# A transformer block on one core: top-2 experts chosen in three groups of batches, and the V product in two visits

**Profiler page.** One profiled execution on the slowest core, in us unless ns is written; L12 is line 12 of the kernel. 1 busy time (PEld: TensorE's weight loads), 2 busy tenths in 40 slices (PEclk: granted clock), 3 DMA queues, 4 the chain that ended last, 5 costly groups with the idle time before them and its releaser, 6 DMA issues.

```text
span 468.8 us, 9364 instructions
## 1 busy us (share of the span) xinstructions
PE 431.4 (92%) x3137; PEld 237.5 (51%) x3137; DVE 358.0 (76%) x1024; ACT 285.2 (61%) x553; POOL 243.2 (52%) x388
## 2 busy tenths in 40 slices
PE   6989899999987799999998999999899999999987
PEld 2534445454443334555454456746374655566545
DVE  5888988668589868997998769676978767677735
ACT  1435777668673446766775678466746465566583
POOL 6113554334441458777878336583928384555700
PEclk9899999999996769999999899999989999999999
DMA  7352763612231323484455237554636572633367
GB/s 219 110 134 51 205 176 90 198 57 76 73 97 63 115 69 101 136 213 140 123 158 154 64 101 196 141 114 128 145 112 121 159 171 77 145 86 87 72 165 222
DMA packets 63593, 59.34 MB, mean 127 GB/s; under 512 B 10370, under 2 KB 52022, under 8 KB 63546
## 3 DMA queue, kind: packets, MB, share of 16 engines
q1 hardware_dynamic: 55696, 54.99, 41.1%
q0 software_dynamic: 6656, 3.38, 5.7%
q10 hardware_dynamic: 1194, 0.38, 0.4%
HBM read 34.57 MB, written 26.90 MB: 131 GB/s over the span
## 4 chain that ended last, share of the span: by engine, by line
PE 63%; DVE 17%; ACT 9%; issue 8%; POOL 1%; DMA 1%; ACTq 0%; POOLq 0%; DVEq 0%
PE bank L1300 15%; PE bank L1281 10%; PE bank L1347 6%; PE bank L1252 6%; PE bank L1212 5%; DVE bank L632 4%; PE bank L1256 3%; PE bank L1339 3%; PE bank L1234 3%; ACT probs L1121 2%; PE bank L1261 2%; DVE rmax L634 2%; ACT rope L1030 1%; ACT rope L1031 1%; PE bank L1219 1%
## 5 line engine op out<-in xcount | busy, mean ns | idle before, releaser
L1121 ACT ACTIVATE probs<-bank 128x512 f32<-128x512 f32 x320 | 183.4, 603 | 118.9 <-PE bank L1281 91.3
L632 DVE CUSTOM_DVE_ANT_0 bank<-bank,wide_mask 128x512 f32<-128x512 f32 (+1 forms) x256 | 157.3, 639 | 68.9 <-PE bank L1252 67.9
L944 POOL TENSOR_SCALAR_AFFINE_SELECT probs<-probs 128x256 f32<-128x256 f32 (+1 forms) x220 | 89.3, 508 | 139.6 <-ACT probs L1121 138.6
L1281 PE MATMUL bank<-Q,K 74*128 74x512 bf16 (+3 forms) x512 | 124.8, 306 | 5.6 <-ACT probs L1121 4.3
L1252 PE MATMUL bank<-K,Q 72*128 72x512 bf16 (+1 forms) x256 | 91.0, 361 | 6.4 <-DVE rmax L632 3.1
L1300 PE MATMUL bank<-probs,vaug 128*32 128x512 f32 (+1 forms) x992 | 77.4, 455 | 3.4 <-DVE rope L583 2.5
L1281 PEld LDWEIGHTS bank<-Q,K 74*128 74x128 bf16 x512 | 47.2, 100 | 62.4 <-issue 26.7
L914 POOL DMA_INDIRECT slot_rows<-xrow,slot x64 | 65.4, 1021 | 19.0 <-issue 17.8
L634 DVE TENSOR_REDUCE rmax<-bank 128x2 f32<-128x512 f32 (+1 forms) x96 | 64.6, 688 | 9.3 <-PE bank L1261 8.9
L931 POOL DMA_INDIRECT ffn_rows<-eo,back x32 | 50.8, 1589 | 10.7 <-issue 10.7
L1300 PEld LDWEIGHTS bank<-probs,vaug 128*32 128x32 f32 x992 | 30.0, 113 | 50.6 <-issue 39.1
(11 more groups left out here) (159 smaller groups left out, 506.6 us busy)
## 6 DMA issues: line engine op xcount, KB each, us to landing
Q<-q_dram SPq DMA_DIRECT2D x31, 288.0 KB
K<-k_dram SPq DMA_DIRECT2D x93, 96.0 KB
o_dram<-osb SPq DMA_DIRECT2D x28, 256.0 KB
q_dram<-parts SPq DMA_DIRECT2D x8, 384.0 KB
k_dram<-parts SPq DMA_DIRECT2D x24, 128.0 KB
ffn_rows<-w2s SPq DMA_DIRECT2D x9, 256.0 KB, 3.6
slot_rows<-w2s SPq DMA_DIRECT2D x8, 264.0 KB, 4.2
dsp<-slot_rows SPq DMA_DIRECT2D x8, 264.0 KB, 3.8
```

Of the source, the lines that this page charges most:

```text
L632: v.tensor_tensor_reduce(cells, cells, wide_mask[:, S - keys:S], 1.0, -BIG, ALU.add, ALU.max, found).then_inc(s["rowmax_done"], 1)
L944: p.affine_select(out=tile, in_=tile, compare_op=ALU.is_ge, fill=0.0, base=0, pattern=[[0, tiles], [1, P]], channel_multiplier=-1).then_in ...
L1121: a.activation(probs[:, j % 2, u * 512:(u + 1) * 512], b_banks[n][:], ACT.Exp, scale=SCALE).then_inc(s["exp_done"], 1)
L1281: ins = t.matmul(b_banks[n][:, c:c + w], K[0:BROWS, j, h, kt * P:(kt + 1) * P], Q[0:BROWS, j, h, kt * P:S], start=(i == 0 or not masked), ...
```

**Old kernel.**

- median of 3 runs: 470.33 us (468.51 to 470.53)
- profiled execution, its own time: 470.58 us
- its span: 468.8 us
- TensorE busy: 431.4 us, 92%
- VectorE busy: 358.0 us, 76%
- ACT busy: 285.2 us, 61%
- GpSimd busy: 243.2 us, 52%
- TensorE's clock, mean: 0.967

**Reference program.**

```python
# B=8 batches, S=512 tokens, C=128 channels, 16 heads of 8; E=8 experts, top K=2, capacity 512, hidden 512
xn = layernorm(x)
# attention
q, k = rope(xn @ Wq), rope(xn @ Wk);  v = xn @ Wv
attn = softmax(causal(q @ k.T / sqrt(8)));  a = (attn @ v) @ Wo
# mixture of experts
logits = relu(xn @ rw1 + rb1) @ rw2 + rb2
vals, ids = top_k(logits, 2);  p = softmax(vals)
pos = place of each token in its expert's list (tokens in order; those past 512 are dropped)
disp[ids, pos] += xn
y = (relu(disp @ ew1 + eb1) @ ew2 + eb2)[ids, pos] * p, summed over the two experts
out = x + a + y
```

**Modification.** The choice of the best two experts, which ran over all eight batches in units 58 to 63, runs in three groups: batches 0 to 3 in units 22 to 24, batches 4 and 5 in units 40 to 42, batches 6 and 7 in units 58 to 60. What follows it (exp of the gap, counts, places, slots) comes three units earlier, and the scatters run from unit 71 to 149 instead of 74 to 151. In quads 4 to 30 the V product's key tiles 0 and 1 are taken in unit 8 and tiles 2 and 3 in unit 9; quads 1 to 3 and the last keep one visit.

```diff
-    TURN_MAX, PROJECT, WEIGH, EVICT_O = 2, 4, 8, 9
+    GROUPS = [(0, 4), (4, 6), (6, 8)]
+    GROUP_AT = [ROUTER_AT[last - 1] + KEEP + 1 for _, last in GROUPS]
+    TURN_MAX, PROJECT, EVICT_O = 2, 4, 9
-    SCATTER_FROM, SCATTER_TO = ROUTED + 17, EXPERT_AT[0] - 16
+    SCATTER_FROM, SCATTER_TO = ROUTED + 14, EXPERT_AT[0] - 18
+    def weigh_at(g, kt):
+        if g == QUADS * B - 1:
+            return 6
+        return (8, 8, 9, 9)[kt] if g in range(QUADS, QUADS * B - 1) else 8
...
-            def best_of(k):
+            def group_of(i):
+                first, last = GROUPS[i]
+                return slice(first * TS, last * TS), slice(first * TS * E, last * TS * E), (last - first) * TS
+            def best_of(k, i):
+                tiles, cols, many = group_of(i)
                 if k == 0:
-                    dve.wait_ge(s["lg_kept"], B)
+                    dve.wait_ge(s["lg_kept"], GROUPS[i][1])
                 cur = (logits, others)[k]
-                step(v.tensor_reduce(top[k][:], grid(cur[:]), AXX, ALU.max))
-                step(v.tensor_tensor(grid(equal[:]), grid(cur[:]), wide(top[k][:], NT), ALU.is_equal))
+                step(v.tensor_reduce(top[k][:, tiles], grid(cur[:, cols]), AXX, ALU.max))
+                step(v.tensor_tensor(grid(equal[:, cols]), grid(cur[:, cols]), wide(top[k][:, tiles], many), ALU.is_equal))
...
             def routing(n):
+                for i, start in enumerate(GROUP_AT):
+                    if n == start:
+                        best_of(0, i)
+                        rank_best(0, i)
+                    if n == start + 1:
+                        mark_best(0, i)
+                        best_of(1, i)
+                    if n == start + 2:
+                        rank_best(1, i)
+                        mark_best(1, i)
                 for k in range(2):
-                    if n == ROUTED + 1 + 3 * k:
-                        best_of(k)
-                    if n == ROUTED + 2 + 3 * k:
-                        rank_best(k)
-                    if n == ROUTED + 3 + 3 * k:
-                        mark_best(k)
-                    if n == ROUTED + 8 + k:
+                    if n == ROUTED + 5 + k:
                         route_weights(k)
...
-                    pe.wait_ge(s["picked_ready"], 1)
+                    pe.wait_ge(s["picked_ready"], len(GROUPS))
...
-                        if u == (6 if last and j == 3 else WEIGH) and g > 0:
+                        if u == weigh_at(g, 0) and g > 0:
...
-                            for kt in range(TS):
+                        for kt in range(TS):
+                            if g > 0 and u == weigh_at(g, kt):
                                 weigh_v(*earlier((b, j)), kt)
```

More of the change, by code:

```diff
@@ L511, in keep_logits @@
                                 ALU.add).then_inc(s["lg_kept"], 1)
-            def best_of(k):
+            def group_of(i):
[3 more added lines that the diff above has]
+                tiles, cols, many = group_of(i)
                 if k == 0:
-                    dve.wait_ge(s["route_loaded"], 16 * 4)
-                    dve.wait_ge(s["lg_kept"], B)
+                    if i == 0:
+                        dve.wait_ge(s["route_loaded"], 16 * 4)
+                    dve.wait_ge(s["lg_kept"], GROUPS[i][1])
@@ new lines, in best_of, with rank_best, mark_best @@
+                step(v.tensor_tensor(grid(equal[:, cols]), grid(cur[:, cols]), wide(top[k][:, tiles], many), ALU.is_equal))
+            def rank_best(k, i):
+                tiles, cols, many = group_of(i)
+                step(v.tensor_tensor(grid(ranked[:, cols]), grid(equal[:, cols]), per_expert(erow[:, 0:E], many), ALU.mult))
+                step(v.tensor_reduce(top[2][:, tiles], grid(ranked[:, cols]), AXX, ALU.max))
+            def mark_best(k, i):
+                tiles, cols, many = group_of(i)
+                step(v.tensor_tensor(grid(hot[k][:, cols]), grid(ranked[:, cols]), wide(top[2][:, tiles], many), ALU.is_equal))
@@ L531, in mark_best @@
                 if k == 0:
-                    step(v.scalar_tensor_tensor(out=others[:], in0=hot[0][:], scalar=-BIG, in1=logits[:], op0=ALU.mult, op1=ALU.add))
+                    step(v.scalar_tensor_tensor(out=others[:, cols], in0=hot[0][:, cols], scalar=-BIG, in1=logits[:, cols], op0=ALU.mult, op1=ALU.add))
                 else:
-                    v.tensor_tensor(gap[:], top[1][:], top[0][:], ALU.subtract).then_inc(s["gap_ready"], 1)
-                    v.tensor_tensor(picked[:], hot[0][:], hot[1][:], ALU.add).then_inc(s["picked_ready"], 1)
+                    v.tensor_tensor(gap[:, tiles], top[1][:, tiles], top[0][:, tiles], ALU.subtract).then_inc(s["gap_ready"], 1)
@@ L537, in route_weights @@
+                    v.tensor_tensor(picked[:, cols], hot[0][:, cols], hot[1][:, cols], ALU.add).then_inc(s["picked_ready"], 1)
             def route_weights(half):
@@ L731, in routing @@
             def routing(n):
-                for k in range(2):
-                    if n == ROUTED + 1 + 3 * k:
-                        best_of(k)
-                    if n == ROUTED + 2 + 3 * k:
-                        rank_best(k)
-                    if n == ROUTED + 3 + 3 * k:
-                        mark_best(k)
-                    if n == ROUTED + 8 + k:
+                for i, start in enumerate(GROUP_AT):
[8 more added lines that the diff above has]
+                        mark_best(1, i)
+                for k in range(2):
+                    if n == ROUTED + 5 + k:
                         route_weights(k)
-                    if n == ROUTED + 10 + k:
+                    if n == ROUTED + 7 + k:
                         sum_places(k)
-                    if n == ROUTED + 13 + 3 * k:
+                    if n == ROUTED + 10 + 3 * k:
                         route_ranks(k)
-                    if n == ROUTED + 14 + 3 * k:
+                    if n == ROUTED + 11 + 3 * k:
                         route_firsts(k)
-                    if n == ROUTED + 15 + 3 * k:
+                    if n == ROUTED + 12 + 3 * k:
                         route_slots(k)
-                if n == ROUTED + 12:
+                if n == ROUTED + 9:
                     route_places()
@@ L1078, in routing @@
             def routing(n):
-                if n == ROUTED + 7:
-                    act.wait_ge(s["gap_ready"], 1)
+                if n == ROUTED + 4:
+                    act.wait_ge(s["gap_ready"], len(GROUPS))
                     a.activation(small[0][:], gap[:], ACT.Exp).then_inc(s["gap_exp"], 1)
@@ L1084, in routing @@
                     a.copy(xrow[:, :, TOKEN], small[7][:]).then_inc(s["rows_ready"], 16)
-                if n == ROUTED + 9:
+                if n == ROUTED + 6:
                     act.wait_ge(s["counts_ready"], 1)
@@ L1373, in side @@
                         sum_logits(r)
-                if n == ROUTED + 8:
+                if n == ROUTED + 5:
                     pe.wait_ge(s["route_loaded"], 16 * 4)
-                    pe.wait_ge(s["picked_ready"], 1)
+                    pe.wait_ge(s["picked_ready"], len(GROUPS))
                     t.matmul(bank_proj[:, 0:NT * E], tri, picked[:], start=True, stop=True)
```

**Outcome.** Faster: a run takes 1.2% less time than it did.

The changed kernel takes 464.96 us, the median of 4 executions (462.70 to 465.58), beside 470.43 for the kernel before (4 executions, 468.51 to 471.03). The ratio is 0.9882, with an interval of 0.9837 to 0.9926. Measured once more on another occasion it was 464.76 us (462.49 to 465.65), ratio 0.9871, 0.9810 to 0.9932. Ratios here leave out executions more than 1.5% above the fastest of their kernel (half of them in the kernel with fill for TensorE, at most two elsewhere), so one can differ from the quotient of two medians.

A forecast was written before the change was run, and what follows sets the result against it. TensorE was taken as the limit for most of the span, VectorE where the experts are chosen. The terms -2.5 - 2 + 1 - 1.5 summed to -5 us, so 465.3 us; range 458 to 471.

The forecast's parts named there:

- The stretch of the choice: Where experts are chosen, VectorE sets the pace; shorter steps give back 2.5 us idle TensorE, about 2 us low clock.
- Later routing steps three units earlier: Routing after the choice: starting its later steps three units sooner gains 1 us.
- The first group: Near 50 to 65 us, where VectorE is busy 13.94 of 15: its added 3.6 us of VectorE lose about 1 us.
- The second group: At about 105 us, VectorE 60 to 80% busy: its added 2.8 us of VectorE cost near nothing.
- The V product in two visits: Breaks up the 2.36 us visit that idles ACT; TensorE isn't waiting then, so about 0.5 us gained at most.

The follow-up runs named there:

- the kernel with fill for TensorE: The kernel before with 17 extra, unused bf16 matmuls on TensorE in each of quads 6 and 7: 470.98 us, ratio 0.9966.

**Why the prediction was right or wrong.**

The total came out (465.3 us forecast, 464.96 measured), in part by luck: its main term holds, but three smaller ones were off, in opposite directions.

- **The stretch of the choice, 4.5 us expected (2.5 of idle TensorE, 2 of low clock): right in kind and about right in size.** The forecast was that VectorE bounds TensorE where the experts are chosen, and that shorter steps give back idle TensorE and some of the low clock behind it. Between units 60 and 80 the profile has 36.00 us before and 31.26 after, 29.57 in a second trace; the granted clock went from 0.72 to 0.84 and 0.88. The proof is the step length: with V in one visit and the last group's steps widened to all eight batches again the stretch was 34.86 us at clock 0.71, beside 28.76 at 0.88 with the short steps. How the gain divides between VectorE's length and the clock is open: extra matmuls put on TensorE there in the kernel before raised the clock from 0.72 to 0.82, but they were work themselves, and the stretch took 37.66 us.
- **Later routing steps three units earlier, 1 us expected: not borne out.** With the choice's last steps over all batches, the stretch was 34.86 us with the later steps early and 34.75 us with them in their old units.
- **The first group, 1 us expected near 50 to 65 us: wrong place, too small.** Its steps, in units 22 to 24, run from 81 to 87 us. Units 20 to 30 grew from 16.02 to 17.75 us, by 1.73, and did so again where the early groups were added to a kernel with the full choice. VectorE was not full there (11.90 of 16.02 us); the steps stand in its order ahead of row maxima for which TensorE now waits 1.4 us. The second group was free, as forecast.
- **The V product in two visits, at most 0.5 us expected, because TensorE does not wait behind the visit: this is the step that failed.** TensorE does not wait right behind it, but elsewhere in the quads it waits for VectorE's row maxima, in units 80 to 150 for 1.2 us before and not at all after. These units, which hold no step of the choice, took 72.49 us before and 71.14 after, and TensorE's idle time in them fell from 4.46 to 2.53 us. Three traces with two visits from quad 4 on have 71.13 or 71.14 us there, seven with one visit in quads 8 to 15 have 72.47 to 73.57, and the one with two visits in quads 8 to 15 alone has 71.95. In the whole program the two visits alone are within the noise (0.9983, 0.9946 to 1.0019). On top of the groups they count for more than their 1.4 us: the groups alone are at 0.9969 (0.9934 to 1.0005), the whole change at 0.9882 (0.9837 to 0.9926).
- **Not foreseen: without the two visits little of the groups' gain is left.** The groups alone measured 468.71 us, 1.2 below before, although their routing stretch is 7.24 us shorter in the trace. There 1.67 us go to the first group, and 2.56 us are lost in units 150 to 180 (40.11 us for 37.55, clock 0.91 for 0.95), with waits of 0.90 us for the row maxima and 2.1 us for the first expert's rows. But the traced execution is one of the fastest, 466.22 us, so this does not account for the median; and the whole change, too, had 38.63 us in those units in its second trace, 1.08 more than before.

So the main cause of the measured 5.5 us is the shorter choice in the routing stretch, 4.7 and 6.4 us in the two traces of the change, of which 1.7 us are paid for the first group; V in two visits takes another 1.4 us out of units 80 to 150. In these traces the three add up to 4.4 and 6.1 us. What remains open is why the median keeps so little of it with the groups alone: the sum of the two parts' ratios would be 0.9952, the whole is 0.9882, and 0.9871 when measured again, though the intervals, taken together, touch. The mean granted clock of the executions is higher with the whole change (0.982) than with the groups alone (0.977) or the visits alone (0.973); no run shows what makes it so.

The Trainium skill says on the page "Perfetto Trace Analysis", section "Optimizing Scalar/DVE Operations", that where these engines are not saturated but cause bubbles on others, breaking up their instructions may let work finish sooner. This case fits in part: VectorE was busy for 76% of the span, but 9.69 of 10 us from 136 to 146 us, where it bounded TensorE, and what helped was that most of the pieces were moved out of that stretch, which went from 36.00 to 31.26 us. It shows the price beside it: 1.73 us where the first pieces were put.

**What to carry to other kernels.**

Where an engine off the critical path bounds a short stretch, moving its work out in pieces can pay by more than the work moved: an estimated 2.4 us less of VectorE went with a stretch 4.7 to 6.4 us shorter here, in which the granted clock rose as well. Price the place where the pieces go by what stands behind them in the engine's order, not by its busy share. When a visit of one engine is split, look at the next question that it asks of another a few instructions later, not only at who is idle during the visit. And a trace is one execution: the one of the groups alone was 4.4 us below the one before, their medians only 1.2 apart.

**What the runs showed of the hardware that was not expected.**

- Two traces of the same changed program differ in where the granted clock falls: units 60 to 80 at 0.84 and 0.88 (31.26 and 29.57 us), units 20 to 30 at 1.00 and 0.90. With the three groups and V in one visit ten executions spread over 5.6 us.
- A low-clock stretch and a new VectorE load in the same place did not add. Units 20 to 30, in one trace each, took 16.02 us with neither, 17.75 us with the first group at full clock, 17.70 us with the group and a clock of 0.90, and 17.70 us at 0.90 without the group (in the kernel before with extra matmuls for TensorE in later quads). With the group at full clock TensorE waits 1.4 us there for row maxima, with the group at the clock of 0.90 it does not.
